# Second convolution of a graph network: seven of eight row gathers issued in two unequal parts

**Profile.** The page is one execution under the profiler, slowest core; times in us unless marked ns, Lnnn a source line. Parts: engine busy times, 40 slices in busy tenths (PEclk is TensorE's granted clock), DMA queues, the critical chain, the costliest instruction groups (busy, mean ns, idle before and its releaser), DMA issues. The chain is left out here.

```text
span 11828.6 us, 151308 instructions
## 1 busy us (share of the span) xinstructions
PE 7558.6 (64%) x30901; PEld 5561.3 (47%) x30902; DVE 6694.8 (57%) x14319; ACT 1745.3 (15%) x4100; POOL 8706.9 (74%) x8330
## 2 busy tenths in 40 slices
PE   6666766666466666656666666566666656666665
PEld 4555655555333333335555555444444433444443
DVE  7888888888644444445666666433333333444444
ACT  0111111111333333321111111000000000000000
POOL 4777777777377777767777777677777767777776
PEclk8888888878555555557777777555555555555555
DMA  4333333323333333332333333222222222222222
GB/s 153 86 85 87 85 86 86 86 84 86 103 87 90 91 90 89 90 83 79 88 90 88 89 88 90 55 59 61 61 61 61 60 56 58 65 65 67 65 65 65
DMA packets 797147, 940.91 MB, mean 80 GB/s; under 512 B 341083, under 2 KB 579461, under 8 KB 796806
## 3 DMA queue, kind: packets, MB, share of 16 engines
q0 software_dynamic: 292864, 654.84, 20.8%
q1 hardware_dynamic: 437302, 250.89, 7.7%
q10 hardware_dynamic: 66640, 32.13, 0.9%
HBM read 845.16 MB, written 59.34 MB: 76 GB/s over the span
## 5 line engine op out<-in xcount | busy, mean ns | idle before, releaser
L364 POOL DMA_INDIRECT c_rows<-rows,idx x3328 | 3248.6, 976 | 1098.7 <-issue 956.6
L1098 PE MATMUL bank<-c_onehot,c_rows 128*128 128x128 f32 x6656 | 2610.5, 497 | 1587.8 <-DMA c_rows<-rows,idx 1428.7
L1060 DVE TENSOR_TENSOR acc<-acc,bank 128x128 f32 x4992 | 1442.6, 289 | 3682.2 <-PE bank L1098 3176.6
L1098 PEld LDWEIGHTS bank<-c_onehot,c_rows 128*128 128x128 f32 x6656 | 1664.3, 311 | 2541.5 <-DMA c_rows<-rows,idx 1952.5
L364 POOL DMA_INDIRECT kv<-kv_rows,idx x1664 | 2164.9, 1301 | 777.0 <-issue 492.6
L364 POOL DMA_INDIRECT w_rows<-rows,idx x1664 | 1630.7, 980 | 684.5 <-issue 505.9
L364 POOL DMA_INDIRECT m_rows<-rows,idx x1664 | 1650.6, 992 | 534.9 <-issue 474.8
L1098 PE MATMUL bank<-w_onehot,w_scaled 128*128 128x128 f32 x3328 | 1301.6, 500 | 837.0 <-ACT w_scaled L1074 793.7
L1098 PEld LDWEIGHTS bank<-w_onehot,w_scaled 128*128 128x128 f32 x3328 | 831.7, 311 | 1311.2 <-ACT w_scaled L1074 1259.6
L1191 PE MATMUL bank<-ident,m_rows 128*128 128x128 f32 x1664 | 470.5, 328 | 741.0 <-DMA m_rows<-rows,idx 737.8
L1074 ACT ACTIVATE w_scaled<-w_rows,w_weight 128x128 f32<-128x128 f32 x1664 | 666.7, 401 | 1437.5 <-DMA w_rows<-rows,idx 1021.3
(11 more groups left out here) (174 smaller groups left out, 7574.4 us busy)
## 6 DMA issues: line engine op xcount, KB each, us to landing
w_a<-in_attr SPq DMA_DIRECT2D x208, 256.0 KB
m_resets<-start_pos SPq DMA_DIRECT2D x208, 256.0 KB
c_rows<-rows,idx POOLq DMA_INDIRECT x3328, 2.5
kv<-kv_rows,idx POOLq DMA_INDIRECT x1664, 3.0
w_rows<-rows,idx POOLq DMA_INDIRECT x1664, 2.5
m_rows<-rows,idx POOLq DMA_INDIRECT x1664, 2.5
idx<-in_src_tiles SPq DMA_DIRECT2D x1040, 4.0 KB
q_win<-q_rows SPq DMA_DIRECT2D x208, 64.0 KB
```

Source lines behind the costliest of these rows:

```text
L364: pool.indirect_dma_start(ring[:, slot, :], None, table, bass.IndirectOffsetOnAxis(ap=mem.idx[:, slot:slot + 1], axis=0)).then_inc(mem.gat ...
L1060: nc.vector.tensor_tensor(window, window, mem.bank[bank][:, k % 4 * P:(k % 4 + 1) * P], ALU.add).then_inc(added, 1)
L1098: nc.tensor.matmul(mem.bank[bank][:, k % 4 * P:(k % 4 + 1) * P], source, onehot[:, m % 2, k, :], start=True, stop=True).then_inc(sums_read ...
```

**Timings so far.**

| | before |
|---|---|
| timed runs, us | 11,839.76 and 11,854.09 |
| span of the profiled execution, us | 11,828.6 |
| GpSimd (POOL) busy | 8,706.9 us, 74% |
| TensorE (PE) busy | 7,558.6 us, 64% |
| VectorE (DVE) busy | 6,694.8 us, 57% |
| ScalarE (ACT) busy | 1,745.3 us, 15% |
| granted TensorE clock, last eight of 40 slices | 0.5 of full speed |
| DMA engines busy, last eight slices | 2 tenths |
| second convolution's gathers, first to last | about 9,690 to 11,802 us |

**Computes.**

```python
def _gcn_conv(x, row, col, norm, W, b):
    h = x @ W
    msg = h[row] * norm[:, None]
    out = jax.ops.segment_sum(msg, col, num_segments=N)
    return out + b
...
h = jax.nn.relu(_gcn_conv(x, row, col, norm, W1, b1))
return _gcn_conv(h, row, col, norm, W2, b2)
...
x = _layernorm(x + _L3_gnn_ref(x, edge_index, L3_gnn_W1, L3_gnn_b1, L3_gnn_W2, L3_gnn_b2), axis=-1)
```

**Modification.** In the second convolution alone the gather of tile k of a batch is issued as one of the first SPLIT[k] rows and one of the rest, except for k = 0. The indices of the rest are loaded a second time, to begin at partition 0 of `rest_idx`, by seven more DMAs per batch. The second gather has semaphores of its own; GpSimd waits for the new index loads of the batch, and TensorE for both parts of a tile. The first convolution and the other passes keep their single gathers.

```diff
--- before.py
+++ after.py
@@ -364,6 +364,30 @@
             pool.indirect_dma_start(ring[:, slot, :], None, table,
                                     bass.IndirectOffsetOnAxis(ap=mem.idx[:, slot:slot + 1], axis=0)
                                     ).then_inc(mem.gathered[slot], 16)
+
+    pipeline(pool, steps, 0, 4, gather)
+
+
+SPLIT = (128, 124, 125, 120, 113, 64, 96, 126)
+
+
+def gather_rows_split(nc, mem, pool, table, ring, steps, released, released_per_step, rounds, rest_idx, rest_loaded, rest_gathered):
+
+
+    def gather(s, i, m, on):
+        pool.wait_ge(mem.idx_loaded[m], 16 * (rounds + i + 1))
+        pool.wait_ge(rest_loaded[m], 112 * (i + 1))
+        wait(pool, released, released_per_step * (s - 3))
+        pool.sem_inc(mem.gather_steps, 1)
+        for k in range(8):
+            slot, at = 8 * m + k, SPLIT[k]
+            pool.indirect_dma_start(ring[0:at, slot, :], None, table,
+                                    bass.IndirectOffsetOnAxis(ap=mem.idx[0:at, slot:slot + 1], axis=0)
+                                    ).then_inc(mem.gathered[slot], 16)
+            if at < P:
+                pool.indirect_dma_start(ring[at:P, slot, :], None, table,
+                                        bass.IndirectOffsetOnAxis(ap=rest_idx[0:P - at, m, k, k:k + 1], axis=0)
+                                        ).then_inc(rest_gathered[slot], 16)
 
     pipeline(pool, steps, 0, 4, gather)
 
@@ -990,6 +1014,7 @@
     rounds = mem.gather_rounds
     mem.gather_rounds += TILES // RING
     weighted = attr64 is not None
+    split = stage["kind"] == "second_conv"
     with ExitStack() as ctx:
         sem = semaphores(nc, ctx, name)
         rows = sb_in(nc, ctx, name + "rows", [P, RING, D])
@@ -1005,6 +1030,9 @@
             attrs_summed, weight_ready, scaled_ready = sem("attrs_summed"), sem("weight_ready"), sem("scaled_ready")
 
         zeroed, onehot_ready, sums_ready, added = sem("zeroed"), sem("onehot_ready"), sem("sums_ready"), sem("added")
+        rest_idx = sb_in(nc, ctx, name + "rest_idx", [P, 4, 8, 8], I32)
+        rest_loaded = [sem(f"rest_loaded{i}") for i in range(4 if split else 0)]
+        rest_gathered = [sem(f"rest_gathered{i}") for i in range(RING if split else 0)]
         pairs = PairStage(nc, mem, ctx, sem, added, **stage)
         block = ctx.enter_context(nc.Block())
 
@@ -1014,6 +1042,10 @@
                 if not on(0):
                     return
                 load_idx(mem, sp, src_tiles, s, m, sums_ready, 8)
+                if split:
+                    for k in range(1, 8):
+                        sp.dma_start(rest_idx[0:P - SPLIT[k], m, k, :],
+                                     src_tiles[SPLIT[k]:P, bass.ds(8 * s, 8)]).then_inc(rest_loaded[m], 16)
                 if weighted:
                     wait(sp, attrs_summed, 2 * (s - 1))
                     sp.dma_start(a64[:, m % 2, :, :], attr64[:, bass.ds(8 * s, 8), :]).then_inc(attrs_loaded[m % 2], 16)
@@ -1026,6 +1058,8 @@
         def _(pool):
             if weighted:
                 gather_rows(nc, mem, pool, table, rows, BATCHES, scaled_ready, 8, rounds)
+            elif split:
+                gather_rows_split(nc, mem, pool, table, rows, BATCHES, sums_ready, 8, rounds, rest_idx, rest_loaded, rest_gathered)
             else:
                 gather_rows(nc, mem, pool, table, rows, BATCHES, sums_ready, 8, rounds)
 
@@ -1094,6 +1128,8 @@
                         source = scaled[:, m % 2, k, :]
                     else:
                         pe.wait_ge(mem.gathered[slot], 16 * (rounds + i + 1))
+                        if split and SPLIT[k] < P:
+                            pe.wait_ge(rest_gathered[slot], 16 * (i + 1))
                         source = rows[:, slot, :]
                     nc.tensor.matmul(mem.bank[bank][:, k % 4 * P:(k % 4 + 1) * P], source, onehot[:, m % 2, k, :],
                                      start=True, stop=True).then_inc(sums_ready, 1)
```

**After the run.** Change in run time: +19.0%.

The kernel with the change takes 14,089.5 us (median of two runs, 14,081.41 and 14,097.59) against 11,846.92 us before: 1.190 times as long, 95% interval 1.1877 to 1.1922, or 2,242.6 us more. The forecast was 13,430 us with a range of 12,700 to 14,000 us; the direction was right and the time lies above the range.

The account below looks back on a forecast made before the run. The prediction took GpSimd's gather issue to bound the second convolution's pass. It added 1,456 x 1.08 = 1,570 us for second gathers to the 11,846.92 us before, with nothing shorter: 13,430 us, range 12,700 to 14,000 us.

Parts of the forecast that it names:

- GpSimd bounds the pass, and that every added issue lies on the path: Second convolution's pass: GpSimd sets the pace, one gather every 1.25 us; 1,456 more issues, each on the pacing engine.
- The price of a second gather: GpSimd, second convolution: 0.78 us fixed plus 0.30 us gap, 1.08 us each, 1,570 us; bounds 437 and 1,813 us.
- uneven spreading over DMA engines is only latency, hidden by the prefetch: Landing of odd-sized parts: 113 rows on one engine take some 4 us, hidden by three batches of prefetch.
- room in a queue: Exception to hidden landing: GpSimd might wait for space in one engine's queue; some gathers already take up to 2.0 us.
- index loads and added waits are hidden: Second convolution: seven small loads per batch and added waits lie on engines with slack, issued batches ahead; no cost.
- The some 20 us per batch: Second convolution's pass: its stated present duration per batch, given as room for the index loads.
- The rival of no slowdown: GpSimd's 0.94 us and gap shrink with rows, smaller parts overlap: about 11,850 us; chance of within 2% 0.02.

**Why the direction was right and the time too low.**

**The main cause.** GpSimd paces the second convolution's pass, and each indirect gather costs it at least 0.85 us and a gap of 0.30 us, however few rows it moves. The change adds 1,456 such instructions, and with all parts cut at multiples of 16 rows, so that no size makes them long, the kernel took 13,513.2 us against 11,846.9 us before: 1,666 us of the 2,243. The other 576 us went away when the sizes 124, 125, 120, 113 and 126 became 112: each of them holds GpSimd longer than a whole gather of 128 rows did, 113 rows most of all (2.37 us against 0.94). The forecast of 13,430 us fell short by 660 us: by these 576, for which it had no term, and by some 83 more, as it priced the added instructions too low.

**That GpSimd bounds the pass, and that every added issue lies on the path: right.** Its time in the pass grew by 2,254 us and the span by 2,251 us. TensorE's busy time on the convolutions' sums hardly changed (2,610.5 and 2,513.1 us); its waits before them grew from 1,587.8 to 3,940.3 us, mostly for the rests.

**The price of a second gather: right in kind, a little small.** The prediction took 0.78 us of the gather's 0.94 us as fixed and added the gap of 0.30 us: 1.08 us, 1,570 us in all. Measured were 1,290.3 us busy and 443.6 us idle for 1,456 rests, 1.19 us each and 1,734 us in all. Part of this difference is that the first parts should have become shorter by the rows they gave up; where all parts were multiples of 16, they did, by 29 ns on average (965 to 936). There the shortest gathers took 0.85 us for 16 rows and some 13 ns more for each further 16, which leaves 0.84 us fixed where the prediction took 0.78. With that figure its own sum gives 1,456 x (0.84 + 0.30) = 1,660 us; measured were 1,666.

**That uneven spreading over DMA engines is only latency, hidden by the prefetch: the step that failed.** The prediction saw that 113 rows might fall to one DMA engine, and counted the some 4 us of transfer as hidden unless GpSimd waits for room in a queue. That much came true: the 113 rows went in 14 packets of 4,096 bytes and one of 512, the 14 one after another within 3.4 us, the last of them ending some 6.6 us after the gather began, and GpSimd waited only 11 us in the whole pass for a buffer. What was missing is a term for the gather instruction itself, which the uneven spreading lengthens. The 113-row part kept GpSimd for 2.37 us instead of 0.94, in 208 batches out of 208, and the 124-row part for 1.28 us. With parts of 112 rows in place of 124, 125, 120, 113 and 126 each took 0.92 us in its shortest case. The sizes account for (1.28 - 0.92) + (1.18 - 0.92) + (0.98 - 0.92) + (2.37 - 0.92) + (0.98 - 0.92) = 2.19 us per batch, 455 us in 208.

No wait for room in a queue is needed for this: with 113 and 125 rows in each other's places the 125-row part took 1.18 to 1.20 us throughout, and the 113-row part's shortest stayed at 2.35 us. In a kernel with six new first parts, from 67 to 122 rows, and new rests of 6 to 61, every shortest duration of these came out within 0.03 us of one rule: deal the rows over the most shares, 16 at most, that divide their number, and count 0.87 us and 13.3 ns per row of one share. The whole kernel came out at 14,651.3 us where the rule gave about 14,650. The 13.3 ns are less than half of the 30 ns per row in which the 113 rows were transferred (3.4 us / 113), so the instruction does not grow at the transfer's pace. The Trainium skill (page DMA: Bandwidth & Descriptors, section Why a DMA increments its semaphore by 16 and not by 1) says that the largest number of engines up to 16 that divides the outer dimension is used, with 127 partitions on one engine as an example; it excepts some direct copies issued from GpSimd, while these gathers are indirect. The durations agree with that choice (113 rows 2.37 us, 112 rows 0.92 us), and so do the packets: 124 rows left 12 of 4,096 and 4 of 3,584 bytes, which is four shares of 31 rows, and the number of packets of every size agrees in all kernels of this case. What GpSimd does in the 13.3 ns per row of a share is not shown.

**A stall that the prediction did not count.** VectorE's one-hot comparison takes 1.22 us per batch. A gather that begins while it runs is held until shortly before its end. In the kernel before this hit, for one, a gather of 128 rows with 0.37 us of the comparison left, which took 1.20 instead of 0.94 us. The gathers of up to 2.0 us, which the prediction put down to room in a queue, were of this kind: all 180 of the two convolutions that took over 1.1 us ran beside a comparison. With the change the 125-row part of tile 2 begins early in the comparison and pays 1.72 - 1.18 = 0.54 us on average, 112 us in 208 batches. With 113 rows at that place it was 2.87 - 2.35 = 0.52 us. With all parts multiples of 16, tiles 2 and 3 paid about 0.23 us per batch together, and with the change 0.63 us, so about 83 of the 576 us are this. The sizes and this stall make 538 us; the remaining 38 us or so are the rests, as those of 4, 3, 8, 15 and 2 rows took 0.02 to 0.05 us longer than those of 16 rows (37 us in 208 batches). The Trainium skill (page SBUF — State Buffer, section Who interferes with whom) says that a VectorE instruction with two inputs in SBUF contends with a GpSimd instruction that reads SBUF. The traces agree: the comparison reads both its inputs from SBUF and holds gathers back, and so does the normalisation's product of two operands in SBUF, in 36 gathers of the kernel after, again by the time it had left less some 0.12 us; 689 gathers of that kernel beside the accumulator's additions, which read one input from PSUM, took at most 0.02 us more than their shortest. The same section tells of a measurement in which a `tensor_tensor` did not stall a DMA; here the comparison, a `tensor_tensor`, held gathers, and the measurement decides. That the reading of SBUF is the reason was not tried by itself.

**That index loads and added waits are hidden: right.** With the seven loads and GpSimd's waits for them kept and every tile gathered whole the kernel took 11,841.4 us, 1.0006 times the time before. TensorE's added waits were not run by themselves; GpSimd's time accounts for the whole loss without them. The some 20 us per batch that the prediction gave the pass fit it with the change (21.0 us), not before (10.2 us).

**The rival of no slowdown: out.** It wanted the instruction and the gap to shrink with the rows. A rest of 2 rows took 0.89 us, and the gap stayed at 0.30 us.

**What to carry to other kernels.**

Where GpSimd's gathers pace a stage, count instructions first: an indirect gather of 2 rows cost 0.89 + 0.30 us here and one of 128 rows 0.94 + 0.30 us, so gathers should be as full as they can be. If one must be cut, cut it at multiples of 16 rows, as 113 rows cost 1.45 us more than 112. Waits and transfers behind a pacing engine can be hidden by prefetch, but the length of its own instructions cannot; ask of each change in shape what it does to that.

**What the runs showed of the hardware.**

- The rule of a fixed part and 13.3 ns per row of one share holds inside the multiples of 16 as well, with 0.84 us fixed: the shortest durations of 16, 32, 64, 96, 112 and 128 rows were 0.85, 0.86, 0.90, 0.91, 0.92 and 0.94 us, some 13 ns for each step of 16 rows. A size that is no multiple of 16 adds about 0.03 us: 120 rows, dealt as 15 x 8, took 0.98 us.
- One more row can cost 1.45 us (112 to 113), and fewer rows can cost more: 67 rows took 1.73 us and 121 rows 1.01 us.
- The gather instruction can be held by another engine: the extra time was the rest of VectorE's comparison less about 0.12 us, as with 0.84, 0.83 and 0.37 us left (0.72, 0.70 and 0.26 us extra). In the kernel with the change 206 gathers began while a comparison ran, and 204 were held so, by the time left less 0.11 to 0.13 us. The two others began 0.01 us after its start or with 0.06 us of it left.
- The software queue's packets depend on the cut, for the same gathered rows: 292,864 in the whole program before, 339,456 with parts in multiples of 16, 409,344 with the change as made and 495,872 with the other sizes. One count gives all four exactly: a gather leaves 16 packets of 4 bytes, and 16 more for every 8 rows, or part of 8, that fall to one share. So 112 rows leave 32 packets and 113 rows 256. Where fewer than 16 shares hold rows, the other packets have 4 bytes per row instead of 512.
